# Reordering the odd steps of an attention pipeline: values and output ahead of scores, weight loads on even steps, softmax factors by pairs

**Profiler page.** One profiled execution on the slowest core, in us unless ns is written; L12 is line 12 of the kernel. 1 busy time (PEld: TensorE's weight loads), 2 busy tenths in 40 slices (PEclk: granted clock), 3 DMA queues, 4 the chain that ended last, 5 costly groups with the idle time before them and its releaser, 6 DMA issues.

```text
span 1850.0 us, 30086 instructions
## 1 busy us (share of the span) xinstructions
PE 1627.1 (88%) x9608; PEld 915.0 (49%) x9609; DVE 1177.5 (64%) x2562; ACT 831.8 (45%) x1118; POOL 714.0 (39%) x614
## 2 busy tenths in 40 slices
PE   0899998995799998899999979999998999999887
PEld 0244443442345565554556545455555454556553
DVE  7787878874746557655575675556556564654664
ACT  2311111112555556445565554465555445555542
POOL 4002111112444456415354462544446344444642
PEclk7899999998799999999999999999998999999998
DMA  5000000000447788202796650177667104768721
GB/s 173 23 1 0 0 0 0 0 0 13 153 94 138 133 150 151 78 1 61 135 165 114 134 130 7 29 137 145 113 122 147 52 1 96 143 117 136 130 76 50
DMA packets 450852, 155.00 MB, mean 84 GB/s; under 512 B 423312, under 2 KB 434314, under 8 KB 450710
## 3 DMA queue, kind: packets, MB, share of 16 engines
q1 hardware_dynamic: 449746, 151.76, 40.8%
q10 hardware_dynamic: 964, 1.51, 0.3%
HBM read 43.18 MB, written 5.18 MB: 26 GB/s over the span
## 4 chain that ended last, share of the span: by engine, by line
PE 50%; issue 9%; DVE 6%; ACT 5%; DMA 2%; SPq 1%; POOL 1%; DVEq 0%; ACTq 0%; POOLq 0%
PE ps L1511 8%; PE ps L64 5%; PE psB L1491 5%; PE ps L66 5%; PE ps L65 5%; PE psA L64 3%; PE psA L65 3%; PE psA L66 3%; PE psB L64 2%; PE psB L66 2%; PE psB L65 2%; PE psA L1491 2%; ACT pr L1127 2%; PE ps L1525 1%; DVE oT L1311 1%
## 5 line engine op out<-in xcount | busy, mean ns | idle before, releaser
L1008 POOL TENSOR_TENSOR p<-pr,p 128x1280 f16<-128x1280 f32 x160 | 420.2, 2626 | 467.6 <-ACT p L1134 447.8
L393 DVE TENSOR_SCALAR oh_src<-iota,ids 128x1250 f16<-128x1250 f16 x352 | 191.4, 544 | 70.2 <-PE p_cnt L573 33.3
L573 PE MATMUL p_cnt<-oh_src,oh_dst 128*128 128x512 f16 (+1 forms) x1056 | 210.3, 343 | 27.4 <-DVE oh_dst L395 27.3
L1134 ACT ACTIVATE p<-pr 128x1280 f16<-128x1280 f32 x160 | 203.0, 1269 | 8.0 <-DMA pT<-p 0.2
L1511 PE MATMUL ps<-pT,v 128*128 128x256 f16 (+3 forms) x1600 | 190.2, 276 | 0.0
L1511 PEld LDWEIGHTS ps<-pT,v 128*128 128x128 f16 (+1 forms) x1600 | 159.7, 100 | 37.0 <-issue 4.4
L1289 DVE CUSTOM_DVE_ANT_0 psB<-psB,edges 128x1250 f32<-128x1250 f32 (+1 forms) x80 | 117.3, 1467 | 91.3 <-PE psB L1491 91.1
L1127 ACT ACTIVATE pr<-psA,small 128x1250 f32<-128x1250 f32 x80 | 104.1, 1302 | 152.1 <-DVE small L1289 152.1
L573 PEld LDWEIGHTS p_cnt<-oh_src,oh_dst 128*128 128x128 f16 x1056 | 86.9, 98 | 148.0 <-DVE oh_dst L395 87.8
L1127 ACT ACTIVATE pr<-psB,small 128x1250 f32<-128x1250 f32 (+1 forms) x80 | 103.9, 1299 | 99.4 <-DVE small L1289 99.4
L1289 DVE CUSTOM_DVE_ANT_0 psA<-psA,edges 128x1250 f32<-128x1250 f32 x80 | 116.9, 1461 | 45.0 <-PE psA L1491 44.6
(11 more groups left out here) (259 smaller groups left out, 3485.7 us busy)
## 6 DMA issues: line engine op xcount, KB each, us to landing
wstage<-in_m_w SPq DMA_DIRECT2D x16, 512.0 KB
pT<-p SPq DMA_TRANSPOSE x320, 3.5
wstage<-in_w_cond SPq DMA_DIRECT2D x8, 512.0 KB
pT<-in_wv SPq DMA_DIRECT2D x32, 128.0 KB, 2.4
pT<-in_wo SPq DMA_DIRECT2D x32, 128.0 KB, 2.6
wstage<-in_wq SPq DMA_DIRECT2D x6, 512.0 KB
wstage<-in_wk SPq DMA_DIRECT2D x6, 512.0 KB
x_scratch<-x SPq DMA_DIRECT2D x1, 2560.0 KB, 8.8
```

The source lines that it names most:

```text
L393: dve.tensor_scalar(oh_src[:, slot, :], iota[:], ids[:, 0, bass.ds(i * SLOTS + slot, 1)], None, ALU.is_equal)
L573: last = pe.matmul(p_cnt[:, a:b], oh_dst[:, slot, :], oh_src[:, slot, a:b], start=False, stop=False)
L1008: pool.tensor_tensor(p16[:, n % 2, 1, :], pr[:, n % 2, :], p16[:, n % 2, 0, :], ALU.subtract).then_inc(p16_lo, 1)
L1134: act.activation(p16[:, n % 2, 0, :], pr[:, n % 2, :], ACT.Copy).then_inc(p16_hi, 1)
```

**Timings so far.**

| | before |
|---|---|
| median of 3 runs | 1850.7 us |
| the profiled execution | 1851.82 us |
| its span on the core | 1850.0 us |
| TensorE busy | 1627.1 us (88%) |
| VectorE busy | 1177.5 us (64%) |
| ScalarE busy | 831.8 us (45%) |
| GpSimd busy | 714.0 us (39%) |
| mean granted TensorE clock | 0.97 |

**Computes.**

```python
def _sparse_attention(x, src, dst, wq, bq, wk, bk, wv, bv, wo, bo):
    q = (x @ wq + bq).reshape(N, H, Dh) * Dh ** (-0.5)
    k = (x @ wk + bk).reshape(N, H, Dh)
    v = (x @ wv + bv).reshape(N, H, Dh)
    scores = jnp.einsum('ehd,ehd->eh', q[src], k[dst])
    smax = jax.ops.segment_max(scores, src, num_segments=N)
    ex = jnp.exp(scores - smax[src])
    denom = jax.ops.segment_sum(ex, src, num_segments=N)
    attn = ex / denom[src]
    out = jax.ops.segment_sum(attn[:, :, None] * v[dst], src, num_segments=N)
    return out.reshape(N, D) @ wo + bo
...
for i in range(NUM_BLOCKS):
    y = _cond_layer_norm(x, cond, s1_w[i], s1_b[i], b1_w[i], b1_b[i])
    x = x + _sparse_attention(y, src, dst, ...)
    y = _cond_layer_norm(x, cond, s2_w[i], s2_b[i], b2_w[i], b2_b[i])
    x = x + jax.nn.relu(y @ m_w1[i] + m_b1[i]) @ m_w2[i] + m_b2[i]
```

**Modification.** On odd steps TensorE now issues the low half of the values and the output product ahead of the scores, so an odd tile's scores stand directly before the next even tile's. VectorE on odd steps likewise does the output's addition and the copy of the values ahead of the mask, and ScalarE the copy ahead of the exponential. Weight loads start on every fourth even step; ScalarE converts one on the next odd step between the copy of the values and the exponential, VectorE at the end of the step after. The softmax factor is made for two tiles at a time: one reciprocal over both, then one operation for each. The factor OS is a constant now and the output weights carry a scale of their own (WO). The second normalization has its work buffers in qk and the MLP's hidden tile in p16, so its first tile starts at step 40 and the wait for the last low half moves behind the drain. Two tiles of the MLP's first product instead of one are issued ahead of each group of second products.

```diff
--- before.py
+++ after.py
@@ -655,19 +655,21 @@
 GROUPS = (NT + 1) // 2
 JOBS = H * 6 + NT
 WIDTH = 2 * P
-OS = 4.0
+WO = 8.0
+OS = 1.0 / 256
 
 LOADS_FIRST = ["cond1", "q0", "q1", "k0", "k1", "bv"]
 LOADS_TICKS = [3, 4, 5, 6, 7]
-LOADS_STEP = {1: "m20", 4: "m21", 7: "m10", 10: "m11", 13: "cond2"}
-LOADS_NEXT = {16: "cond1", 19: "bv", 30: "q0", 33: "q1", 36: "k0", 39: "k1"}
+LOADS_STEP = {0: "m20", 4: "m21", 8: "m10", 12: "m11", 16: "cond2"}
+LOADS_NEXT = {20: "cond1", 24: "bv", 30: "q0", 34: "q1", 38: "k0", 42: "k1"}
 
 LATE = ["v0", "v1", "o0", "o1"]
 JOBS_EARLY = 4
 V_STEPS = {0: (1, 2), 1: (3, 4, 5), 2: (6, 7), 3: (8, 9)}
 V_AHEAD = 1
-TICKS_DRAIN = {41: (0, 1), 42: (2,), 43: (3,), 44: (4,), 45: (5,)}
+TICKS_DRAIN = {40: (0,), 41: (1,), 42: (2,), 43: (3,), 44: (4,), 45: (5,)}
 TICKS_EARLY = 6
+UPS_AHEAD = 2
 LAG = 4
 
 
...
-            seq.append(("up", (c + 1) * KD))
+            seq += [("up", (c + 1) * KD + j) for j in range(UPS_AHEAD)]
         for t in range(4 * c, min(4 * c + 4, NT)):
             seq.append(("down", t))
             if last:
@@ -736,7 +738,7 @@
             if not last and t >= NT - 2:
                 seq.append(("job", t - (NT - 2)))
         if c < 2:
-            seq += [("up", (c + 1) * KD + j) for j in range(1, KD)]
+            seq += [("up", (c + 1) * KD + j) for j in range(UPS_AHEAD, KD)]
     if not last:
         seq += next_tick(2 * NT) + [("job", 2), ("late", 0)] + next_tick(2 * NT + 1) + [("job", 3), ("late", 1)]
     return seq
...
-        xn = [pr[:, i, 0:D] for i in range(2)]
-        yn = [pr[:, i, D:2 * D] for i in range(2)]
+        qk_f32 = qk[:].rearrange("p a b c -> p (a b c)").bitcast(F32)
+        xn_of = {False: [pr[:, i, 0:D] for i in range(2)],
+                 True: [qk_f32[:, i * 2 * D:i * 2 * D + D] for i in range(2)]}
+        yn_of = {False: [pr[:, i, D:2 * D] for i in range(2)],
+                 True: [qk_f32[:, i * 2 * D + D:(i + 1) * 2 * D] for i in range(2)]}
         pTv = [pT[:, :, i, :].rearrange("p a (t c) -> p a t c", t=NT) for i in range(2)]
         wide = pT[:].rearrange("p a b c -> p (a b c)").bitcast(F32)
         first_raw = [v[:].rearrange("p a b c -> p (a b c)").bitcast(F32)[:, j * 2 * D:(j + 1) * 2 * D] for j in range(4)]
         late_raw = [wide[:, j * 2 * D:(j + 1) * 2 * D] for j in range(len(LATE))]
         x_in = wide.rearrange("p (t d) -> p t d", t=NT)
-        hid = qk[:].rearrange("p a b c -> p (a b c)").bitcast(F32)[:, 0:2 * 512].rearrange("p (a c) -> p a c", a=2)
...
-                for n in range(STEPS + 1):
-                    if n >= 1:
+                for n in range(DRAIN):
+                    if 1 <= n <= STEPS:
                         turn_high(b, n - 1)
...
                         v_jobs(b, range(V_AHEAD))
+                    values(b, n)
+                    if n < STEPS and n - 1 in steps:
+                        split(names[i], loads_before(b) + i)
+                        i += 1
                     if n < STEPS:
                         exponential(b, n)
-                    values(b, n)
                     if n < STEPS:
                         rows_high(b, n)
                     v_jobs(b, V_STEPS.get(n, ()))
-                    if n - 1 in steps:
+                    second_half(b, drain_ticks(n))
+                    if n >= STEPS and n - 1 in steps:
                         split(names[i], loads_before(b) + i)
                         i += 1
-                    if n == min(TICKS_DRAIN):
-                        act.wait_ge(p16_lo, (b + 1) * STEPS)
-                    second_half(b, drain_ticks(n))
+                act.wait_ge(p16_lo, (b + 1) * STEPS)
                 second_half(b, mlp_sequence(last))
 
             def second_half(b, items):
                 for kind, k in items:
                     if kind == "norm":
-                        norm(k, norms_before(b))
+                        norm(k, norms_before(b), k < NT)
...
 
             def inverse(b, n):
 
-                m = small[0:rows(n % NT), n % 8, :]
-                dve.wait_ge(exp_done, b * STEPS + n + 1)
-                dve.reciprocal(m[:, 2:3], m[:, 1:2])
-                dve.tensor_scalar(m[:, 3:4], m[:, 0:1], -NOEDGE / KAPPA / 8, OS / WS, ALU.is_lt, ALU.mult).then_inc(inv_done, 1)
+                pair = small[:, n % 8:n % 8 + 2, :]
+                dve.wait_ge(exp_done, b * STEPS + n + 2)
+                dve.reciprocal(pair[:, :, 2:3], pair[:, :, 1:2]).then_inc(inv_done, 1)
 
             def scale(b, n):
 
-                m = small[0:rows(n % NT), n % 8, :]
-                dve.wait_ge(inv_done, b * STEPS + n + 1)
-                dve.tensor_scalar(m[:, 3:4], m[:, 3:4], m[:, 2:3], None, ALU.mult).then_inc(out_scaled, 1)
+                dve.wait_ge(inv_done, b * (STEPS // 2) + n // 2 + 1)
+                for i in range(2):
+                    m = small[0:rows((n + i) % NT), (n + i) % 8, :]
+                    dve.tensor_scalar(m[:, 3:4], m[:, 0:1], -NOEDGE / KAPPA / 8, m[:, 2:3], ALU.is_lt,
+                                      ALU.mult).then_inc(out_scaled, 1)
 
             def values(b, n):
                 G = values_at(n - 1)
                 if G is not None:
                     w = sum(rows(2 * (G % GROUPS) + i) for i in range(2))
                     dve.wait_ge(oT_hi, b * H * GROUPS + G + 1)
-                    dve.scalar_tensor_tensor(oT[:, 1, 0:w], ps6[:, 0:w], 1.0 / (WS * OS), oT[:, 0, 0:w], ALU.mult, ALU.subtract).then_inc(oT_lo, 1)
+                    dve.scalar_tensor_tensor(oT[:, 1, 0:w], ps6[:, 0:w], OS, oT[:, 0, 0:w], ALU.mult, ALU.subtract).then_inc(oT_lo, 1)
 
             def output(b, n):
                 if output_at(n) is None:
@@ -1333,24 +1345,27 @@
                         project(b, n // NT)
                     if n == 0:
                         v_jobs(b, range(V_AHEAD))
+                    if n % 2:
+                        output(b, n)
+                        values(b, n)
                     if n < STEPS:
                         mask(b, n)
-                    if 2 <= n < STEPS + 2:
-                        scale(b, n - 2)
-                    if 1 <= n <= STEPS:
-                        inverse(b, n - 1)
+                    if n % 2 and 3 <= n <= STEPS + 1:
+                        inverse(b, n - 3)
                     v_jobs(b, V_STEPS.get(n, ()))
-                    output(b, n)
-                    values(b, n)
+                    if n % 2 == 0:
+                        output(b, n)
+                    if n >= STEPS:
+                        second_half(b, drain_ticks(n))
+                    for k in stats_at(n):
+                        dve.wait_ge(out_added, b * STEPS + (H - 1) * NT + k + 1)
+                        stats(k, norms_before(b))
+                    if n % 2 and 3 <= n <= STEPS + 1:
+                        scale(b, n - 3)
                     if n - 2 in steps:
                         split(names[lowered], loads_before(b) + lowered)
                         lowered += 1
-                    for k in stats_at(n):
-                        dve.wait_ge(out_added, b * STEPS + (H - 1) * NT + k + 1)
-                        stats(k, norms_before(b))
-                    if n == min(TICKS_DRAIN):
-                        dve.wait_ge(p16_lo, (b + 1) * STEPS)
-                    second_half(b, drain_ticks(n))
+                dve.wait_ge(p16_lo, (b + 1) * STEPS)
                 second_half(b, mlp_sequence(last))
 
             def second_half(b, items):
...
                 names = block_loads(last)
                 for n in range(DRAIN):
                     boundary = n % NT == 0 and n < STEPS
+                    if n % 2:
+                        values_low(b, n)
+                        output(b, n)
                     if boundary:
                         project(b, n // NT)
                         output(b, n)
@@ -1554,14 +1572,16 @@
                     if n < STEPS:
                         scores(b, n)
                     v_jobs(b, V_STEPS.get(n, ()))
-                    if not boundary:
+                    if n % 2 == 0 and not boundary:
                         output(b, n)
+                    if n == STEPS:
+                        pe.wait_ge(stage_lo, loads_before(b) + names.index("cond2") + 1)
+                        pe.wait_ge(exp_done, (b + 1) * STEPS - 1)
+                    if n == STEPS + 1:
+                        pe.wait_ge(exp_done, (b + 1) * STEPS)
+                    second_half(b, drain_ticks(n), last)
+                    if n % 2 == 0 and not boundary:
                         values_high(b, n)
-                    values_low(b, n)
-                    if n == min(TICKS_DRAIN):
-                        pe.wait_ge(exp_done, (b + 1) * STEPS)
-                        pe.wait_ge(stage_lo, loads_before(b) + names.index("cond2") + 1)
-                    second_half(b, drain_ticks(n), last)
                 second_half(b, mlp_sequence(last), last)
 
             def second_half(b, items, last):
```

(25 more changed lines are left out.)

**After the run.** Slower: a run takes 1.2% more time than it did.

| | before | after |
|---|---|---|
| median | 1850.7 us | 1873.4 us (1867.0 to 1875.9) |
| ratio, 95% interval | | 1.0117 [1.0086, 1.0147] |
| span of the profiled execution | 1850.0 us | 1873.3 us |
| TensorE busy | 1627.1 us | 1635.7 us |
| mean granted TensorE clock (1 is full speed) | 0.970 | 0.968 |

The change made the kernel slower by about 23 us, against a forecast of 42 us faster.

The account below looks back on a forecast made before the run. The prediction took TensorE to bound the kernel in the attention, with only its idle time to win: 1850.7 us - 42 (new orders) + 8 (DMA) - 8 (drain, MLP, buffers) = about 1809 us, range 1782 to 1845.

Parts of the forecast that it names:

- TensorE bounds the attention and only its idle time can be won.: Attention: TensorE was busy 38.77 and 36.38 of 40 us at full clock; no matmul is removed, so only idle time counts.
- The new orders win most of 61 us of TensorE's waits, about 42 us: Attention's odd steps: waits for oT (47.9 us) and for ps7 to be read (13.2 us) mostly go, about 42 us won.
- DMA is busy and may give back 8 us, through transposes that come late.: Attention's odd tiles: less time for mask, exponential, subtraction and transposes, some 13 us; DMA, busy 0.87 in places, may cost 8 us.
- The way to lose that it named: Transposes behind weight loads make TensorE wait 1 us per tile pair, 80 us in all, giving about 1865 us; slower: 0.10.
- Drain, MLP and buffers win 8 us.: End of attention and MLP: an earlier start and other buffers cut TensorE's idle time, perhaps 8 us over four blocks.
- Pairwise factors relieve VectorE, which isn't the limit.: Softmax factors made for two tiles at once relieve VectorE, which isn't the limit; no time of its own in the sum.

**Why the prediction was wrong.**

The main cause of the slowdown is one line's place on ScalarE. The change puts the conversion of a staged weight load ahead of the odd tile's exponential, one step after the load is issued, and in 25 of its 38 cases the load has not landed by then. ScalarE's waits for loads rose from 28.8 to 120.7 us. Moving that conversion two steps later, in the same place of its step (and VectorE's half of it one step later), took the changed kernel from 1873.4 to 1796.1 us; putting it back behind the exponential in its old step, and nothing else, gave 1827.0 us. Moving only the conversion ahead of the exponential in the old kernel took that from 1848.9 to 1920.7 us, and ScalarE's waits for loads from 28.8 to 90.8 us. So it works in both directions.

The Trainium skill, "TensorE: Matmul & The Clock Gate", section "Architectural detail: the array is 16× 32×32, not 1× 128×128", says that ScalarE and VectorE take their instructions strictly in order. By that, one conversion that waits holds back all that stands behind it; the trace agrees: an exponential whose mask was done at 603.80 us started at 608.65, behind a conversion that waited 5.74 us.

Point by point:

- *TensorE bounds the attention and only its idle time can be won.* Half right. No matmul was removed and idle time decides, but the time of the matmuls themselves wasn't fixed. The same 9608 matmuls were busy for 1635.7 us in the changed kernel and 1609.7 us in the one with the conversion two steps later (mean granted clock 0.968 and 0.983). Of the 79.0 us between their spans (1873.3 and 1794.3 us), 26.0 are slower matmuls and 53.0 idle time.
- *The new orders win most of 61 us of TensorE's waits, about 42 us: those for oT (the copied values that the output product reads) and those for ps7 (the bank that it writes).* The size was near, under a condition that the prediction didn't see. With no load waited for, undoing the new orders cost 37.9 us (1796.1 to 1834.0 us). In the old kernel, with its load slots and its drain, the same orders alone gave 1857.6 us against 1850.0: nothing to win. The waits for oT fell in all runs with the new orders (47.9 us before, 11.5 to 20.1 us with them). Those for ps7 didn't fall but rose, from 13.2 us before to 32.1 us in the fastest run, and of the 39.8 us between the profiled spans without and with the new orders (1834.1 and 1794.3 us) 11.5 us are faster matmuls (1621.2 and 1609.7 us busy), for which the prediction had no term. So that 42 us came near is in part luck.
- *DMA is busy and may give back 8 us, through transposes that come late.* This is the step that failed. It looked for the lateness of DMA in the transposes, for which TensorE waited 6.6 us in all after the change, and passed over the weight loads, whose landing ScalarE waits for. The diff showed the conversion ahead of the exponential; the prediction put its wait at nothing, without a reason, and counted only what the copies of the values gain by coming early. The way to lose that it named, 1 us at each pair of tiles for the transposed low halves, 80 us in all, was the wrong wait too: for low halves TensorE waited 5.0 us, and that its 1865 us lie close to the 1873.4 us measured is luck. The term belongs at about 77 us instead of 8 (1873.4 less 1796.1): 46 us of it goes with the place behind the exponential (1827.0 us), the other 31 us only with the later step on both engines.
- *Drain, MLP and buffers win 8 us.* The rest of the change without the new orders and without load waits gave 1834.0 us against 1849.7 us for the kernel before, 16 us, in which load slots, factors and the later conversion are included; how they share it wasn't separated.
- *Pairwise factors relieve VectorE, which isn't the limit.* VectorE's busy time fell from 1177.5 to 1149.0 us; what that was worth was not run alone.

What stays open: why the orders alone win nothing in the old kernel. Its trace shows VectorE waiting 28.2 us for conversions and normalized tiles in the drain coming later (33.1 us of waits, 18.5 before), but no run took these away one at a time, and the old kernel was not run with the new orders and the later conversion together. So 38 us is what the orders win in the changed kernel, and not a price that holds in any other. With the conversion put back behind the exponential in its old step, the changed kernel took 1827.0 us, 31 us above the later conversion; there ScalarE still waited 19.9 us for loads and VectorE 40.3 us for conversions.

**What to carry to other kernels.**

Before work that waits for a DMA is moved ahead of the step's critical operation, read in the timeline when that DMA is issued and when it lands: here the load's issue stood behind transposes and its landing 4.25 us later, and where ScalarE had waited 28.8 us for loads in the old kernel, it waited 90.8 us once the conversion alone stood ahead of the exponential, and the kernel took 72 us longer. The Trainium skill, "DMA: Bandwidth & Descriptors", section "Rules for kernel authors", advises to issue a DMA early and to wait on its semaphore late; the runs agree: with the load issued in the same step and the conversion that waits for it two steps later, the changed kernel was 77 us faster. What a reordering wins can hang on the waits around it: the same new orders won 38 us where no load was waited for and nothing in the old kernel, so look for the waits of the engines beside it before a wait that it removes is counted as time.

**What was not expected of the hardware.**

The idle time behind which TensorE's clock was down could be short: behind waits of 2.10 and 3.83 us the granted clock stood at 0.53 and 0.50 in the next windows, the lower of its two levels being 1.2 GHz, half of 2.4 GHz. After the 2.10 us one set of scores took 3.31 us instead of 1.77, so this wait cost at least 1.5 us more than its own length. The length of a wait alone didn't decide it: in the next block, behind 2.01 us of the same kind of wait, one set of scores took its 1.77 us, and the granted clock stood at 1.00. Both in TensorE's timeline after the change:

```profile
610.08 3.31 PE L1506 MATMUL psB<-qk 128*128 128x512 f16 x9 [2.10 <-ACT pr L1135]
```

```profile
1079.55 1.77 PE L1506 MATMUL psB<-qk 128*128 128x512 f16 x9 [2.01 <-ACT pr L1135]
```

The window of the second one (length, busy us and count of PE, PEld, DVE, ACT and POOL, granted clock, DMA share, GB/s):

```profile
1079.50:1082.00 2.50, 1.77 (x9) 0.80 (x9) 0.63 (x1) 2.41 (x3) 0.97 (x1) 1.00 0.00 0
```
